# The state-space stage of a sandwich block: one product bank per scan step, and delta summed on GpSimd

## What was changed

The table of products is rewritten by single scan steps, with one bank in a step nearly everywhere, where before a pair of steps issued up to four banks together. The steps of the layer norms move too: the sum and centring, the square, and the mean of squares are now named by single steps, and VectorE's reduction stands two or three steps behind ScalarE's square, where before both stood in one step. ScalarE empties the banks of the preceding step in every step. The sum that completes softplus, `delta + soft`, goes from VectorE to GpSimd, into one block with the product `delta * xx` that follows it, at steps 21 and 25 (before: VectorE in steps 27 and 29, GpSimd's product at steps 28 and 30). `GATE_0` goes from step 18 to 23. The first batch's gate products stay in step 0 of batch 0. The rest of the diff renames arguments from the pair `n` to the step `s`.

```diff
         PRODUCTS = {
-            0: (("turn", 0), ("turn", 1)),
-            2: (("out", 0), ("out", 1)),
-            3: (("conv", 0, 0),),
-            4: (("conv", 0, 1),),
-            5: (("gate", 0, 0), ("gate", 0, 1)),
-            6: (("conv", 1, 0),),
-            7: (("conv", 1, 1),),
-            8: (("gate", 1, 0), ("gate", 1, 1)),
-            10: (("rows", 0), ("rows", 1)),
-            11: (("delta", 0, 0), ("delta", 0, 1)),
-            12: (("delta", 1, 0), ("delta", 1, 1), ("rturn", 0), ("rturn", 1)),
-            13: (("q", 0), ("q", 1)),
-            14: (("k", 0), ("k", 1)),
-            15: (("v", 0), ("v", 1)),
+            0: (("turn", 0),), 1: (("turn", 1),),
+            2: (("conv", 0, 0),), 3: (("conv", 0, 1),),
+            4: (("out", 0),), 5: (("out", 1),),
+            6: (("gate", 0, 0),), 7: (("gate", 0, 1),),
+            8: (("conv", 1, 0),), 9: (("conv", 1, 1),),
+            10: (("gate", 1, 0),), 11: (("gate", 1, 1),),
+            14: (("rows", 0),), 15: (("rows", 1),),
+            17: (("delta", 0, 0),), 18: (("delta", 0, 1),),
+            20: (("delta", 1, 0),), 21: (("delta", 1, 1),),
+            25: (("rturn", 0),), 26: (("rturn", 1),),
+            27: (("q", 0),), 28: (("q", 1),),
+            29: (("k", 0),), 30: (("k", 1),),
+            31: (("v", 0), ("v", 1)),
         }
         LAST_PRODUCTS = {
-            0: PRODUCTS[0],
-            2: PRODUCTS[2],
-            10: (("rturn", 0), ("rturn", 1)),
-            11: PRODUCTS[13],
-            12: PRODUCTS[14],
-            13: PRODUCTS[15],
+            3: (("out", 0),), 4: (("out", 1),),
+            22: (("rturn", 0),), 23: (("rturn", 1),),
+            24: (("q", 0),), 25: (("q", 1),),
+            26: (("k", 0),), 27: (("k", 1),),
+            28: (("v", 0), ("v", 1)),
         }
...
-        AHEAD, TURN, OUT, ROWS, EARLY = 1, 0, 2, 10, 2
-        GATES = (5, 8)
+        TURN, ROWS, EARLY = 1, 15, 4
+        OUT, RTURN, KS = (5, 4), (26, 23), (30, 27)
         FIRST = [psC[:, 0], psC[:, 1], psB[:, 0, 0:HB], psB[:, 0, HB:L]]
         STEPS, LAG = NH2 * NS, 2
 
-        SILU_AT, SOFT_AT = (5, 8), (11, 12)
-
-
-        DELTA = (13, 14)
-        SUBTRACT = {14: (0, 0), 15: (0, 1), 0: (1, 2), 1: (1, 3)}
-        MIDDLE = {15: (0, 0), 0: (1, 1), 1: (1, 2), 2: (1, 3)}
-        LOWEST = {0: (1, 0), 1: (1, 1), 3: (1, 2), 4: (1, 3)}
-
-        ADD_1, GATE_1, ADD_0, GATE_0 = 1, 2, 17, 18
-
-        def norm_y(b):
-
-            return 3 if b == B - 1 else 4
-
-        def norm_f(b):
-
-            return 6 if b == B - 1 else 7
-
-        def norm_r(b):
-
-            return 8 if b == B - 1 else 9
-
-        SPLIT, DELTA_AT = (23, 24, 25), (27, 29)
-
-        def norm_x(b):
-
-            return 10 if b < 0 else 1
-
-        def X_MEAN(b):
-
-            return 2 * norm_x(b) + 1
-
-        def X_CENTRE(b):
-
-            return 2 * norm_x(b) + 1
-
-        def X_SQUARE(b):
-
-            return 2 * norm_x(b) + 3
-
-        LAST_SUBTRACT = {13: (0, 1), 14: (2, 3)}
-        LAST_MIDDLE = {13: (0, 1), 14: (2, 3)}
-        LAST_LOWEST = {14: (0, 1), 15: (2, 3)}
-
-        def split_piece(table, last, n, b):
-
-            if n in table:
-                back, p = table[n]
+        SILU_AT, SOFT_AT = (8, 12), (19, 22)
+        ADD_1, GATE_1, ADD_0, GATE_0 = 1, 2, 17, 23
+        SPLIT, DU_AT = (16, 17, 18), (21, 25)
+
+
+        NORM_X = (3, 4, 6)
+        NORM_Y = ((9, 10, 12), (7, 8, 10))
+        NORM_F = ((15, 16, 19), (13, 14, 16))
+        NORM_R = ((21, 21, 23), (18, 18, 20))
+        SUBTRACT = ({29: (0, 0), 30: (0, 1), 0: (1, 2), 1: (1, 3)}, {26: 0, 27: 1, 28: 2, 29: 3})
+        MIDDLE = ({30: (0, 0), 31: (0, 1), 1: (1, 2), 2: (1, 3)}, {27: 0, 28: 1, 29: 2, 30: 3})
+        LOWEST = ({31: (0, 0), 0: (1, 1), 2: (1, 2), 4: (1, 3)}, {29: 0, 30: 1})
+        LOWEST_LATE = (2, 3)
+
+        def of(pair, b):
+
+            return pair[b == B - 1]
+
...
-                def other_work(n, b, before, after):
+                def other_work(s, b, before, after):
 
                     prev, nxt, later = b - 1, b + 1, b + 2
-                    if later < B and n == norm_x(b) + 2:
+                    if later < B and s == NORM_X[2]:
                         root()
                         if later:
                             pool.wait_ge(bank_done, emptied_by(b, TURN))
                         nc.gpsimd.tensor_tensor(xn[:], cen[:], bc(rstd, QT), ALU.mult).then_inc(xn_ready, 1)
                         pool.wait_ge(xn_ready, later + 1)
                         pool.sem_inc(norm_ended, 1)
-                    if after and n - 1 in DELTA:
-                        h = DELTA.index(n - 1)
+                    if after and s in DU_AT:
+                        h = DU_AT.index(s)
+                        d = delta[nxt % 2][:, h, :]
+                        pool.wait_ge(soft_ready, nxt * NH2 + h + 1)
+                        nc.gpsimd.tensor_tensor(d, d, soft[:, h, :], ALU.add).then_inc(delta_ready, 1)
                         pool.wait_ge(delta_ready, nxt * NH2 + h + 1)
                         nc.gpsimd.tensor_tensor(du[nxt % 2][:, h, :], delta[nxt % 2][:, h, :], xx[:, nxt % 2, h, :], ALU.mult).then_inc(du_ready, 1)
...
-                for b in range(-2, B + 1):
-                    for n in range(NS):
-                        other_work(n, b, 1 <= b < B, 0 <= b + 1 < B)
-                        if not 0 <= b < B:
+                for b in range(-2, B):
+                    for s in range(STEPS):
+                        other_work(s, b, 1 <= b < B, 0 <= b + 1 < B)
+                        if b < 0:
                             continue
-                        for j in range(b * STEPS + 2 * n, b * STEPS + 2 * n + 2):
-                            pool.wait_ge(cbc_ready, (j + 1) * NB)
-                            pool.wait_ge(scans, j + 1)
-                            nc.gpsimd.tensor_tensor(state[:, j % STATES, :], state[:, j % STATES, :], cbc[:, j % CSLOTS, :], ALU.mult).then_inc(hc_ready, 1)
+                        j = b * STEPS + s
+                        pool.wait_ge(cbc_ready, (j + 1) * NB)
+                        pool.wait_ge(scans, j + 1)
+                        nc.gpsimd.tensor_tensor(state[:, j % STATES, :], state[:, j % STATES, :], cbc[:, j % CSLOTS, :], ALU.mult).then_inc(hc_ready, 1)
+                for p in LOWEST_LATE:
+                    pool.wait_ge(part2_ready, (B - 2) * 2 * NB + p + 1)
+                    nc.gpsimd.tensor_tensor(parts[:, p, 2, :], rest[:, p, :], parts[:, p, 1, :], ALU.subtract).then_inc(parts_ready, 1)
...
-                        if step % 2:
-                            for product_n in products(step // 2, b, b >= 1, b + 1 < B):
-                                product(*product_n)
+                        for product_s in products(step, b, b >= 1, b + 1 < B):
+                            product(*product_s)
                 for j in range(B * STEPS - LAG, B * STEPS):
                     sum_states(j)
-                for product_n in products(OUT, B, True, False):
-                    product(*product_n)
+                for s in range(OUT[0] + 1):
+                    for product_s in products(s, B, True, False):
+                        product(*product_s)
...
                 for b in range(B):
-                    for n in range(NS):
-                        for step in range(2 * n, 2 * n + 2):
-                            j = b * STEPS + step
-                            if j + 2 < B * STEPS:
-                                decay(j + 2)
-                            if step % 2 == 0:
-                                for product_n in (products(n - AHEAD, b, b >= 1, b + 1 < B) if n else products(NS - 1, b - 1, b >= 2, False)):
-                                    empty(*product_n)
-                            if j + 1 < B * STEPS:
-                                copy_c(j + 1)
-                        squares_at(n, b)
-                        middle_parts(n, b)
+                    for step in range(STEPS):
+                        j = b * STEPS + step
+                        if j + 2 < B * STEPS:
+                            decay(j + 2)
+                        for product_s in (products(step - 1, b, b >= 1, b + 1 < B) if step else products(STEPS - 1, b - 1, b >= 2, b >= 1)):
+                            empty(*product_s)
+                        if j + 1 < B * STEPS:
+                            copy_c(j + 1)
+                        squares_at(step, b)
+                        middle_parts(step, b)
                         if b + 1 < B:
-                            functions(n - AHEAD, b + 1)
-                for product_n in products(NS - 1, B - 1, True, False):
-                    empty(*product_n)
-                for product_n in products(OUT, B, True, False):
-                    empty(*product_n)
+                            functions(step, b + 1)
+                for s in range(OUT[0] + 1):
+                    for product_s in products(s, B, True, False):
```

(135 more changed lines are left out.)

13 lines of the change are left out of this document (4 added, 9 removed).

## The computation

```python
def _selective_scan(u, delta, A, B, C, D):
    dA = exp(einsum('bld,dn->lbdn', delta, A))
    dBu = einsum('bld,bln,bdl->lbdn', delta, B, u)
    def step(carry, inp):
        a, bu, c = inp
        carry = a * carry + bu
        return carry, einsum('bdn,bn->bd', carry, c)
    ...
    return y + u * D[:, None]

def attn_ref(x, ...):                       # x: (4, 1024, 128)
    xx, res = split(x @ in_w.T, 2)          # 256 channels each
    xx = silu(causal_depthwise_conv4(xx) + conv_b)
    delta, B, C = split(xx @ xproj_w.T, [8, 24])   # 16 states
    delta = softplus(delta @ dt_w.T + dt_b)
    y = _selective_scan(xx, delta, -exp(A_log), B, C, D)
    return (y * silu(res)) @ out_w.T

def ffn_ref(x, ...):
    h = x + _attention(_rmsnorm(x, ln1_w), wq, wk, wv, wo)   # 16 heads of 8
    return h + _moe(_rmsnorm(h, ln2_w), gate_w, w1, w2, w3)  # 8 experts, top 2

x = x + layernorm(attn_ref(layernorm(x)))
x = x + layernorm(ffn_ref(layernorm(x)))
```

## The kernel as it stood

| what | value |
|---|---|
| median of 3 runs | 1884.48 us (1879.95 to 1885.14) |
| the profiled execution: own time, span | 1879.01 us, 1877.2 us |
| granted TensorE clock, mean | 0.945 of full speed |
| TensorE matmul busy | 1702.4 us, 91% |
| VectorE busy | 1429.5 us, 76% |
| ScalarE busy | 1038.1 us, 55% |
| GpSimd busy | 507.7 us, 27% |

### One profiled run, no edit

One profiled execution on the slowest core, in us unless ns is written; L12 is line 12 of the kernel. 1 busy time (PEld: TensorE's weight loads), 2 busy tenths in 40 slices (PEclk: granted clock), 3 DMA queues, 4 the chain that ended last, 5 costly groups with the idle time before them and its releaser, 6 DMA issues. The chain is left out here.

```text
span 1877.2 us, 20341 instructions
## 1 busy us (share of the span) xinstructions
PE 1702.4 (91%) x7632; PEld 726.9 (39%) x7632; DVE 1429.5 (76%) x1998; ACT 1038.1 (55%) x1292; POOL 507.7 (27%) x284
## 2 busy tenths in 40 slices
PE   5798887897886888899999999999999879999997
PEld 2233332443332422233333333333332456666665
DVE  2878979888898888788888888888884345555555
ACT  3678566766754515566666666666667522222221
POOL 2656666766787762000000000000000100000000
PEclk9798998998888969999999999999999869999999
DMA  2000000000020122511111111111000000000000
GB/s 70 1 1 1 0 1 0 28 17 1 6 62 4 45 59 51 129 27 27 26 27 26 27 24 28 27 26 24 4 2 1 1 1 1 6 6 7 12 6 12
DMA packets 32362, 38.60 MB, mean 21 GB/s; under 512 B 7041, under 2 KB 19593, under 8 KB 32265
## 3 DMA queue, kind: packets, MB, share of 16 engines
q1 hardware_dynamic: 32264, 37.31, 8.8%
HBM read 26.94 MB, written 9.96 MB: 20 GB/s over the span
## 5 line engine op out<-in xcount | busy, mean ns | idle before, releaser
L1338 DVE TENSOR_REDUCE mpiece<-banks 128x1 f32<-128x512 f32 x1024 | 640.1, 683 | 93.9 <-PE banks L1176 90.8
L1304 ACT ACTIVATE probs<-psS 128x1024 f32<-128x1024 f32 x512 | 496.0, 1021 | 242.4 <-PE psS L1192 242.0
L491 POOL TENSOR_TENSOR state<-state,cbc 128x1024 f32<-128x1024 f32 x128 | 325.0, 2549 | 170.7 <-DVE state L910 160.1
L910 DVE TENSOR_TENSOR_SCAN state<-dA,psB 128x1024 f32<-128x1024 f32 x128 | 292.5, 2285 | 5.8 <-POOLq L459 2.1
L595 PE MATMUL psY<-state,ident 128*128 128x512 f32 x512 | 269.1, 652 | 6.9 <-POOL state L491 6.3
L1202 PE MATMUL banks<-probs,vq 128*32 128x512 f32 x2048 | 273.7, 605 | 0.0
L1176 PE MATMUL banks<-k_stack,q_stack 96*128 96x512 bf16 x768 | 264.8, 384 | 5.4 <-DVE mpiece L1338 5.1
L1192 PE MATMUL psS<-q_stack,k_stack 128*128 128x512 bf16 x768 | 228.6, 381 | 7.4 <-DMA q_stack<-m_parts 6.7
L1637 ACT ACTIVATE gate<-psA 128x512 f32<-128x512 f32 x128 | 76.3, 597 | 255.3 <-PE psU L1609 255.3
L1118 POOL COPY vq<-v_all 128x256 f32<-128x256 f32 x16 | 6.3, 400 | 646.0 <-PE banks L1202 646.0
L1674 DVE TENSOR_TENSOR hT<-gate,psU 128x512 f32<-128x512 f32 x128 | 88.0, 688 | 120.1 <-ACT gate L1637 120.1
(11 more groups left out here) (208 smaller groups left out, 1654.5 us busy)
## 6 DMA issues: line engine op xcount, KB each, us to landing
q_stack<-scratch SPq DMA_DIRECT2D x108, 64.0 KB
k_stack<-scratch SPq DMA_DIRECT2D x108, 64.0 KB
scratch<-parts SPq DMA_DIRECT2D x36, 128.0 KB
early<-scratch SPq DMA_DIRECT2D x72, 64.0 KB
out<-xs SPq DMA_DIRECT2D x8, 256.0 KB, 2.3
scratch_v<-conv_w SPq DMA_DIRECT2D x6, 256.0 KB, 2.0
v_all<-scratch_v SPq DMA_DIRECT2D x3, 512.0 KB, 4.2
scratch<-attn SPq DMA_DIRECT2D x4, 256.0 KB
```

Of the source, the lines that this page charges most:

```text
L491: nc.gpsimd.tensor_tensor(state[:, j % STATES, :], state[:, j % STATES, :], cbc[:, j % CSLOTS, :], ALU.mult).then_inc(hc_ready, 1)
L910: nc.vector.tensor_tensor_scan(state[:, j % STATES, :], dA[:, j % SLOTS, :], psB[:, j % 2, :], 0.0, ALU.mult, ALU.add).then_inc(scans, 1)
L1304: nc.scalar.activation(probs[:, u % 2, pair, :], psS[:, pair, :], ACT.Exp, scale=SCALE).then_inc(exp_done, 1)
L1338: nc.vector.reduce_max(mpiece[:, i % 2, n:n + 1], next_slot(), AX).then_inc(slot_emptied, 1)
```

## Expected

VectorE was taken to set the scan stage's pace, closely followed by TensorE. The terms 27 + 10 - 4 = 33 us less gave 1851 us, with 8 chances in 10 between 1830 and 1873.

## On the chip

Faster: a run takes 1.4% less time than it did.

| kernel | median | against before, 95% interval |
|---|---|---|
| before | 1882.46 us (4 runs) | |
| after | 1855.93 us (1855.17 to 1856.30, 4 runs) | ratio 0.9858 [0.9841, 0.9876] |

The account below looks back on a forecast made before the run.

Parts of the forecast that it names:

- largest term: Scan loop: VectorE's waits for the squares and for the broadcast of B, 27 us saved out of 67.5.
- the two kinds: VectorE's waits in the scan stage: 31.6 us for ScalarE's square, nearly all removable, and 35.9 us for TensorE's broadcast of B.
- TensorE's 127 us: Scan stage, middle batch: TensorE busy 127 of 150 us, coming closer as a limit as VectorE gets quicker.
- The table of single banks: Scan loop: one bank per step shortens the longest waits for B, though products remain; counted within the 27 us.
- the adjacent convolutions: Scan loop: two convolutions in adjacent steps could stall TensorE's ordered stream by 10 to 15 us a batch.
- The moved sum: Softplus sum moved to GpSimd: 13.8 us off VectorE in 8 instructions, six of them, about 10 us, in the loop.
- GpSimd's crowding: Steps 19 to 25: GpSimd falls behind, TensorE's sum of states and next broadcast of B wait; about 3 us given back.
- its slower sum ahead of the loop: Fill of the pipeline: GpSimd's sum is slower there, 1 us given back.
- GpSimd's price: Moved sum on GpSimd: about 2.36 us each, the duration of its product of the same shape.
- The slow case: Scan loop: adjacent convolutions and GpSimd's crowded steps each stall TensorE 10 to 15 us a batch, 1895 us; slower 0.06.

## Afterwards

### Why the prediction was right, and where its sum was not

The forecast was 33 us less, 1851 us within 1830 to 1873; measured were 26.5 us less, 1855.9 us. The direction and the main mechanism came as forecast, a wait removed by distance. That the total was so near is in part luck: two parts of its largest term were wrong in opposite directions.

**The main cause of the measured outcome is the distance between ScalarE's square and VectorE's reduction.** In the kernel before both stood in one step. VectorE waited 31.6 us in 11 places of the loop, and each such wait stood ahead of a scan, so the engines that wait for the scan stood behind it. Moving only the reductions one step later in the kernel before took 39.7 us off (1882.35 to 1842.64 us) and left 0.9 us of that wait; putting only the reductions back in the changed kernel added 37.3 us (1855.93 to 1893.22 us). Nothing else in the change is as large, and without this part the change would have made the kernel slower.

**The step that was mis-sized: "I take the two kinds together at 27 us saved out of 67.5".** The two kinds were the wait for the squares and the wait for the broadcast of B. With the sum of softplus left on VectorE the changed kernel took 1860.56 us, so all the rest of the change gave 21.8 us and not 27. It is made of some 40 us won by the distance and 18 us lost by the new table and places. The forecast held back on the first, since TensorE, busy for 127 of 150 us, seemed close behind, and gave the table a small gain instead of a loss.

In the kernel before, the distance alone gave more than the 31.6 us of waiting. VectorE's account of the loop adds up to it: 38.0 us shorter, of which it was idle for 30.1 us less and busy for 7.9 us less (512.5 to 504.5). Instructions on SBUF took less time: the gate product's mean went from 1.63 to 1.20 us, the centring's from 1.47 to 1.24. TensorE's busy time fell by 18 us (497.1 to 478.9) with the same work, as its granted clock rose from 0.91 to 0.94 or 0.95 in the last three batches. TensorE's 127 us were thus in part a result of the slower clock and not a floor. The runs do not separate what the clock was worth: it may be why the wait for B did not grow.

In the new table the distance, two or three steps, gave less than the wait that it removed: 37.3 us, where putting the reductions back brought 56.5 us of waiting for the square. With the distance, the wait for B is 42.9 us and without it 12 to 14 us less, and the wait for the rows 9.0 us where it was 3.3. Part of the removed time came back as other waits, as the forecast had assumed.

**The table of single banks was sized with the wrong sign.** It was counted as a small help against the wait for B. The new table and places alone, with the reduction near and the sum on VectorE, took 1900.38 us against 1882.35: 18.0 us slower. Beside a kept distance they cost 17.9 us (1842.64 against 1860.56 us). In the first pair the loss stands in the wait for the square (51.3 us against 31.6): ScalarE now empties a bank in the same step as most of its squares and, in the longest such wait, reached the square only after it had waited 3.5 us for a convolution. In the second pair the wait for B is 40.2 us against 32.6, VectorE waits 9.8 us for the rows that it splits, one step behind their product, and its own work is 5.4 us longer. By batch the second pair's loop loses 5.3, 3.2, 7.1 and 0.8 us. Which product or place costs how much was not found. Moving the split two steps later gave 4.4 us (1855.93 to 1851.52 us). Setting the adjacent convolutions apart, which the forecast named as a danger, changed nothing (1856.38 against 1855.93 us).

**The moved sum was worth less than its instructions.** The forecast was 10 us in the loop, less 3 us given back by GpSimd's crowding and 1 us by its slower sum ahead of the loop, that is 6 us. Putting the sum back on VectorE cost 4.6 us (1855.93 to 1860.56 us). The total was right within 2 us. VectorE's work in the loop was 6.4 us shorter with the sum on GpSimd, not 10: the gate products beside the crowded GpSimd stretched from 1.20 to up to 2.70 us, 4.1 us in all, and this was not in the forecast. The crowding gave back less than was said: VectorE was idle in the loop for 1.9 us more (58.7 to 60.6), while TensorE's wait for GpSimd's states was 12.2 us and, with the sum on VectorE, 6.1 (6.0 before). The loss ahead of the loop did not come: the first scan started at 55.68 us, and at 56.69 with the sum on VectorE.

**Behind the loop the forecast had nothing, and 3.4 us were lost there.** In the profiled executions that part took 1230.5 us before and 1233.9 after, though its code is untouched. VectorE's wait for TensorE ahead of its first reduction of the attention stage is 7.8 us, where it was 4.9; the cause was not tested.

GpSimd's price was sized right, 2.36 us for an addition of 1024 floats in a partition. The Trainium skill, "GPSIMD Engine Reference", section "Elementwise — side-by-side cycle accounting", gives about 2.6 cycles an element for its two-input `tensor_tensor`; at the 1.2 GHz of its section "Specifications" that is an estimate of 2.2 us, and the trace agrees within 7%.

**The danger came by another way than named.** The slow case was put at 1895 us, by adjacent convolutions and a crowded GpSimd. Kernels near that time did occur, 1893 and 1900 us, but only where the reduction stood in the square's step.

### What to carry to other kernels

Where several engines run in fixed order, look first for a consumer placed in the same step as its producer: one step of distance gave 39.7 us here, and two or three steps 37.3 us in the new table. The length of the recorded wait is only a rough guide to its price. Removing 31.6 us of it from the kernel before gave 39.7 us, as other work got shorter too, and removing 56.5 us in the new table gave 37.3, as other waits grew. The busy time of the second engine, read while the first waits, is no floor: TensorE's fell from 497.1 to 478.9 us with the same work. And a table that spreads work evenly is not better for being even: test it apart from the fix that came with it, here it cost 18 us, and the kernel before with the distance alone (1842.64 us) is 13.3 us faster than the whole change.

### What the runs showed of the hardware

VectorE's work on SBUF stretches beside GpSimd. The same gate product took 1.20 us at least and 2.70 us at most in the kernel after, the cast of 64x1024 0.69 to 1.78 us, while the scan, with one input in SBUF and one in PSUM, kept 2.285 us in the mean in every kernel. The gate product of 2.70 us at 167.9 us and the cast of 1.78 us at 144.2 us both ran beside GpSimd products, which took from 164.9 to 172.8 us and from 143.0 to 145.4 us. The gate product's group, and the cast's, in the kernel after:

```profile
L790 DVE TENSOR_TENSOR sres<-xx,sres x8: 1198/1213/2704, 167.9 to 625.7; 128x1024 f32<-128x1024 f32 x8
```

```profile
L844 DVE CAST stack<-soft x4: 686/1774/1780, 44.9 to 431.0; 64x1024 bf16<-64x1024 f32 x4
```

The Trainium skill, "GPSIMD Engine Reference", section "Key points", says that GpSimd shares its SBUF interfaces with VectorE and contends with VectorE instructions of two SBUF inputs or of a two-port mode; the gate product has two SBUF inputs, and the trace agrees, with up to 1.5 us for one instruction.

TensorE's clock fell in a stretch in which it stood idle. In the kernel before, VectorE waited 0.9 us for the square at 600 us and scanned only behind its reduction, so that TensorE stood idle for 3.8 us. The granted clock was at its upper level (2.4 GHz) ahead of that, fell within it, and was at the lower one (1.2 GHz, 0.50 in the row) for the next 4 us, in which the pair of broadcasts of B took 1.04 us where it had taken 0.60. First the windows of the kernel before, then its TensorE in order of time:

```profile
596.00:600.00 4.00, 2.52 (x9) 1.07 (x8) 3.90 (x3) 2.31 (x4) 2.21 (x1) 1.00 0.00 0
600.00:604.00 4.00, 0.46 (x2) 0.00 (x0) 3.22 (x2) 0.75 (x1) 0.99 (x1) 0.82 0.00 0
604.00:608.00 4.00, 3.75 (x7) 1.79 (x8) 3.96 (x4) 2.56 (x4) 3.58 (x3) 0.50 0.01 2
608.00:612.00 4.00, 4.00 (x11) 1.42 (x10) 3.96 (x3) 2.54 (x4) 3.68 (x3) 0.83 0.00 0
```

```profile
597.71 0.60 PE L581 MATMUL psB<-stack,sel 96*128 96x512 bf16 x2 [1.48 <-DVE state L910]
...
604.25 1.04 PE L581 MATMUL psB<-stack,sel 96*128 96x512 bf16 x2 [3.79 <-DVE state L910]
```

A long wait of VectorE need not mean a long idle time of TensorE. VectorE waited 3.9 us for the square from 247 us on, but TensorE had products to do, stood idle for only 1.97 us ahead of the next broadcast of B, and kept the upper level (1.00 from 248 to 260 us):

```profile
254.43 0.60 PE L581 MATMUL psB<-stack,sel 96*128 96x512 bf16 x2 [1.97 <-DVE state L910]
```
